# A vision layer on 32 images: the first image's embedding ahead of the weights' setup, hand-written first and last turns, and squared lengths spread by transfers

## The chip, the cores and the metric

One core of a Trainium2 chip runs the whole program. The time is the device time of one execution in microseconds. The core has five engines with instruction queues of their own: PE (TensorE, matrix products), DVE (VectorE), ACT (ScalarE), POOL (GpSimd) and SP (SyncE, which here only issues transfers). They wait for each other by semaphores that the kernel places by hand.

## What is computed

Each of the 32 images is cut into 441 patches of 768 values, embedded into 256 features, and then goes through one attention block, in which each token attends to its 32 nearest neighbours, and one block with 64 slices for each head:

```python
h = patches @ Wtok.T + btok                              # 441 x 256 for each image
# attention on x = layernorm(h), 8 heads of 64
x2 = sum(x * x, axis=-1)
d2 = x2[:, None] + x2[None, :] - 2 * x @ x.T             # without the diagonal
adj = the 32 smallest of each row of d2
attn = softmax(where(adj, q @ k.T / 8, -inf))
h = h + (attn @ v) @ Wout + bout
# slices on x = layernorm(h)
sw = softmax(((x @ Wx + bx) @ Wslice + bslice) / temp)   # 64 slices a head
token = sw.T @ (x @ Wfx + bfx) / sw.sum()
token = softmax((token @ Wq) @ (token @ Wk).T / 8) @ (token @ Wv)
h = h + (sw @ token) @ Wout2 + bout2
```

## The kernel before

**Tiles.** The 441 tokens lie in four blocks of 128 rows (the last holds 57). Products are taken with operands split into a high and a low float16 part (`split_product`, lines 571 to 573: three products for one); the embedding and a few small ones run in float32. ACT writes the high parts, DVE or POOL the low ones. The neighbours of a token come from `gram` (x @ x.T), of which DVE takes 2 * gram - x2 (`scalar_tensor_tensor`, line 1362); `neighbours` then takes the eight largest and strikes them out, four times (lines 1377 and 1379), and `masks` turns what was struck out into an additive mask.

**Turns.** `over_images` calls `body(Turn(n))` for n from -2 to 33 on each engine. In turn n five images are in work, by role: G = n+2 (embedding `tok`, layer norm), F = n+1 (gram, neighbours, first q, k and scores), B = n (scores, softmax, products with v), A = n-1 (projection, second layer norm, logits, `fxs`, slice tokens), Z = n-2 (attention between slice tokens, output). In the first and the last turns roles are empty and their calls are left out, but what remains keeps the order of the full turn. That order is written out by hand for each engine in its `body`, and differs from engine to engine.

**The softmax.** 14 steps an image, each of two tiles of 128x441: PE `score_step`, DVE `row_minima` (line 1289: adds the mask, takes the row's minimum), ACT `exps` (965), DVE `recips` (1296), ACT `high_probs` (976), POOL `low_probs` (1675 and 1681), SP `turn_probs` (transposes by DMA), PE `pv`.

**The slice path.** PE `logits`, DVE `logits` and `logit_sums` (reciprocals on line 1440), ACT `logit_exp`, POOL `slice_weights` (1755), ACT `high_sw`, POOL `low_sw` (1737), PE `tokens`, which waits for the last `low_sw`. `bias_h2` (1749) adds the last bias to the residual on POOL.

**PSUM.** `front` and `rest` are rings of two banks each. `front_slots` and `rest_slots` list which product takes the next slot in a turn, and a product waits until what stood in its bank before has been read.

**The layer norm and the squared lengths.** After the embedding DVE has the moments (`tok_moments`), POOL takes the root (`root1`, lines 1689 to 1695), ACT and POOL write the high and low part of z (`high_z`, `low_z`), and SP transposes them (`turn_z`). The squared length of a token is 256 times a 128x4 value per block, `x2row`. DVE needs it along the row, the same on all 128 partitions. POOL multiplies `x2row` into an identity (`squares`, line 1719: 128x512), PE multiplies that with a matrix of 256s (`norms`, line 653, in float32, in a slot of `front`), and ACT copies the bank to `x2` (line 1023).

**Setup.** SP issues all weights first (line 403), then the patches. PE waits for all weights (`consts_in`) and for DVE's first copies, multiplies some weights with each other (lines 555 to 563) and then waits for the whole setup. ACT writes the high parts of four weights (954 to 957), DVE the low parts and what comes of PE's products (1237 to 1272). Only then does the first `tok` begin.

## Time and profile before

| | us |
|---|---|
| three runs, median (lowest to highest) | 2746.0 (2745.36 to 2748.61) |
| the profiled execution | 2746.26 |
| its span, first to last instruction | 2744.4 |
| PE busy in the span | 2566.5 (94%) |
| DVE busy | 2354.4 (86%) |
| POOL busy | 2172.9 (79%) |
| ACT busy | 1915.2 (70%) |
| DMA, share of 16 engines | 75.2% |

The profile is one execution. PE's busy time counts products from start to modelled end; its clock ("PEclk") is what the chip granted, 1.00 being full. A row of a timeline begins with start and duration in us; "[1.76 <-DVE lrec L1440]" at its end is idle time of the engine ahead of it and what ended it. Turns are told apart by a product that occurs once in each: the one of line 653 for the squared lengths starts at 240.0, 320.0 and so on up to 2482.3.

### The profile page before, as it was taken

How to read it: one execution, taken by the hardware profiler on the slowest of the kernel's cores; microseconds unless marked ns; L12 is line 12 of the kernel's file. 1: busy time of each engine (PE TensorE's matmuls, PEld its weight loads, DVE VectorE, ACT ScalarE, POOL GpSimd, SP SyncE). 2: the span in 40 equal slices, each digit the busy share in tenths (PEclk: the TensorE clock that was granted, in tenths of full speed). 3: DMA queues.
4: the chain of work that ended last, by engine and by line, in shares of the span. 5: the costliest groups of instructions: out<-in, count | busy, mean ns of one | idle time of the engine just before them, and what ended most of it. 6: DMA issues, size and time to landing. Idle time of an engine off the chain costs nothing. (4 is left out here: it accounts for less than half of the span.)

```text
span 2744.4 us, 63811 instructions
## 1 busy us (share of the span) xinstructions
PE 2566.5 (94%) x19106; PEld 1559.5 (57%) x19106; DVE 2354.4 (86%) x6801; ACT 1915.2 (70%) x4325; POOL 2172.9 (79%) x2596
## 2 busy tenths in 40 slices
PE   3789999999999999999999999999999999999965
PEld 2345566656555665655566565566656556665533
DVE  3789999998999999899999989999999999998742
ACT  1477777777777777777777777777777777777642
POOL 1488888888888888888888888888888888888741
PEclk8899999999999999999999999999999999999986
DMA  3487877888787888788778877878887787887741
GB/s 117 85 148 142 142 140 143 152 145 138 142 143 142 140 152 145 138 144 141 142 140 152 146 138 142 142 140 143 152 145 139 138 144 141 144 151 125 117 82 28
DMA packets 1345816, 372.58 MB, mean 136 GB/s; under 512 B 1255200, under 2 KB 1344064, under 8 KB 1345472
## 3 DMA queue, kind: packets, MB, share of 16 engines
q1 hardware_dynamic: 1345472, 368.49, 75.2%
q8 instruction: 155, 2.54, 0.4%
q14 instruction: 189, 1.55, 0.2%
HBM read 56.07 MB, written 14.45 MB: 26 GB/s over the span
## 5 line engine op out<-in xcount | busy, mean ns | idle before, releaser
L1681 POOL TENSOR_TENSOR probs<-en,probs 128x441 f16<-128x441 f32 x896 | 914.4, 1043 | 124.0 <-ACT probs L976 119.5
L965 ACT ACTIVATE sm<-sm,nmx 128x441 f32<-128x441 f32 x896 | 583.9, 655 | 236.0 <-DVE nmx L1289 235.9
L1675 POOL TENSOR_SCALAR en<-sm,rec 128x441 f32<-128x441 f32 x896 | 584.1, 665 | 167.1 <-DVE rec L1296 167.1
L1289 DVE CUSTOM_DVE_ANT_0 sm<-scores,mask 128x441 f32<-128x441 f32 x896 | 515.9, 613 | 79.4 <-PE scores L603 29.2
L976 ACT ACTIVATE probs<-sm,rec 128x441 f16<-128x441 f32 x896 | 545.6, 656 | 53.3 <-DMA probsT<-probs 26.9
L646 PE MATMUL front<-wtok_s,patches 128*128 128x256 f32 x1536 | 367.8, 390 | 11.6 <-DVE bias_rows L1210 9.9
L646 PEld LDWEIGHTS front<-wtok_s,patches 128*128 128x128 f32 x1536 | 283.3, 191 | 86.1 <-issue 38.9
L1379 DVE MATCH_REPLACE8 score<-top,score 128x441 f32<-128x441 f32 x512 | 305.0, 605 | 0.0
L1377 DVE MAX8 top<-score 128x8 f32<-128x441 f32 x512 | 288.9, 607 | 1.2
L636 PE MATMUL rest<-probsT,v_h 128*64 128x441 f16 x2048 | 240.0, 355 | 13.9 <-DVE fx_l L1210 10.9
L571 PE MATMUL front<-zT,wqkv_h 128*128 128x441 f16 x512 | 181.0, 353 | 6.9 <-DVE q_l L1210 3.7
L572 PE MATMUL front<-zT,wqkv_h 128*128 128x441 f16 x512 | 179.5, 351 | 0.0
L573 PE MATMUL front<-zT,wqkv_l 128*128 128x441 f16 x512 | 179.4, 350 | 0.0
L1755 POOL TENSOR_TENSOR sw<-sw,lrec 128x512 f32<-128x512 f32 (+1 forms) x128 | 117.0, 935 | 69.2 <-DVE lrec L1440 69.2
L965 ACT ACTIVATION_READ_ACCUMULATOR sm<-sm,nmx 128x1 f32 x896 | 169.5, 189 | 0.0
L636 PEld LDWEIGHTS rest<-probsT,v_h 128*64 128x64 f16 x2048 | 112.2, 110 | 99.5 <-issue 47.3
L571 PE MATMUL rest<-wout_h,oT_h 128*128 128x256 f16 x512 | 139.6, 273 | 0.1
L573 PE MATMUL rest<-wout_h,oT_l 128*128 128x256 f16 x512 | 139.6, 273 | 0.0
L572 PE MATMUL rest<-wout_l,oT_h 128*128 128x256 f16 x512 | 139.6, 273 | 0.0
L603 PE MATMUL scores<-k_h,q_h 64*128 64x441 f16 x384 | 136.6, 356 | 1.7 <-DVE nmx L1289 1.6
L604 PE MATMUL scores<-k_h,q_h 64*128 64x441 f16 x384 | 136.6, 356 | 0.0
L1737 POOL TENSOR_TENSOR sw_hl<-sw,sw_hl 128x512 f16<-128x512 f32 (+1 forms) x128 | 131.3, 1036 | 6.1 <-ACT sw_hl L1017 6.0
(238 smaller groups left out, 7095.9 us busy)
## 6 DMA issues: line engine op xcount, KB each, us to landing
patches<-xt SPq DMA_DIRECT2D x96, 384.0 KB, 4.3
probsT<-probs SPq DMA_TRANSPOSE x1024, 3.3
patches<-xt SPq DMA_DIRECT2D x64, 192.0 KB, 3.4
out<-res SPq DMA_DIRECT2D x32, 384.0 KB
swT<-sw_hl SPq DMA_TRANSPOSE x128, 3.2
out<-res SPq DMA_DIRECT2D x32, 57.0 KB
probsT<-wqkv SPq DMA_DIRECT2D x1, 1024.0 KB, 6.2
probsT<-wout SPq DMA_DIRECT2D x2, 512.0 KB, 7.9
```

The lines of the kernel that those rows point to most:

```text
L571: mm(out_, lhs[0], rhs[0], start=first, stop=False)
L572: mm(out_, lhs[0], rhs[1], start=False, stop=False)
L573: return mm(out_, lhs[1], rhs[0], start=False, stop=last)
L636: last = mm(bank_[own, 0:TOKENS], v_[:, m, p * P + j * DH:p * P + (j + 1) * DH], probsT[:, 2 * (p % 2) + j, x * NT + m, 0:TOKENS], start=f ...
L646: last = mm(bank_[:, 0:E], patches[t % 2][:, k, :], wtok_s[:, k, :], start=(k == 0), stop=(k == KT - 1))
L965: A_(sm[n][:, 0:TOKENS], sm[n][:, 0:TOKENS], ACT.Exp, scale=-1.0, bias=nmx[:, n:n + 1], accum_out=den[:, n:n + 1]).then_inc(exp_done, 1)
L976: A_(probs[n][:, 0, 0:TOKENS], sm[n][:, 0:TOKENS], ACT.Copy, scale=rec[:, n:n + 1]).then_inc(high_done, 1)
L1289: V.tensor_tensor_reduce(out=sm[n][:, 0:TOKENS], in0=score_banks[n][:, 0:TOKENS], in1=mask[B.turn()][:, t, 0:TOKENS], scale=-SCALE, scalar ...
L1377: V.max(out=top8[:, i, :], in_=score[:, i, 0:TOKENS]).then_inc(knn_step, 1)
L1379: V.match_replace(out=score[:, i, 0:TOKENS], in_to_replace=top8[:, i, :], in_values=score[:, i, 0:TOKENS], imm_value=TAKEN).then_inc(knn_s ...
L1675: G_.tensor_scalar(en[j][:, 0:TOKENS], sm[n][:, 0:TOKENS], rec[:, n:n + 1], 1.0, ALU.mult, ALU.mult)\
L1681: G_.tensor_tensor(probs[n][:, 1, 0:TOKENS], en[j][:, 0:TOKENS], probs[n][:, 0, 0:TOKENS], ALU.subtract)\
```

## The change

- **Setup.** The embedding's weights and bias have a semaphore of their own (`first_in`) and are loaded first, then the first two blocks of patches, then all other weights. PE and DVE do the four `tok` of the first image, and DVE its moments, and only then their `setup()`. POOL and ACT wait for DVE's memsets alone (`setup_vec` 1) besides the weights; PE's first product with q or k weights waits for the whole setup. The product of the q and k matrices of the slices goes to a bank of the scores.
- **Squared lengths.** `norms` on PE and ACT, its slot in `front_slots` and `x2diag` are gone. POOL multiplies `x2row` by 256. SP writes its four columns into a line of DRAM (`line_x2`: four transfers of 128 values of 4 bytes) and then reads the line back to all 128 partitions (`spread_x2`: one transfer). DVE's first gram step waits for that.
- **First and last turns.** `over_images` calls `opening()` for turns -2 to 0 and `closing()` for turns 31 to 33; `body` runs for turns 1 to 30. On each engine both are lists of calls in an order of their own.
- **Order of the repeated turn.** On each engine some calls change places: on SP `load(G, 0)` goes ahead of `turn_z`, `turn_probs(A, 13)` ahead of `turn_sw(Z, 2)` and `store` behind `load(G, 2)`; on PE q 3 follows score steps 5 and 6, v 3 follows the outputs, `tok(G, 0)` and `tok(G, 1)` go ahead of pv 0 and pv 1, score step 13 goes ahead of q 1, and q 2, score steps 0 and 1 go ahead of pv 2; on POOL `bias_h2` goes from behind `low_probs(B, 9)` to behind `low_probs(B, 0)` of the next turn, `squares` to directly behind `root1`, and `slice_weights(A, 3)` behind `low_z(G, 0)`; on DVE among others row minima 3, `low_k(B, 2)` and `low_v(B, 0)` go some operations back and `recips(B, 11)` ahead of the first `logit_sums`; on ACT `fxs(A, 2)` goes to the next turn.

The diff, cut to its core:

```diff
-                       ("G", "tok", 3), ("F", "k", 1), ("F", "q", 1), ("G", "x2", 0), ("F", "q", 2)]
+                       ("G", "tok", 3), ("F", "k", 1), ("F", "q", 1), ("F", "q", 2)]
...
-        def over_images(body):
-
-            for n in range(-2, BATCH + 2):
+        def over_images(opening, body, closing):
+
+            opening()
+            for n in range(1, BATCH - 1):
                 body(Turn(n))
+            closing()
...
+            for t, dram in first_consts:
+                sp.dma_start(t, dram).then_inc(first_in, 16)
+            for t in range(2):
+                sp.dma_start(patches[t][:], xt[0][:, :, cols_of(t)]).then_inc(patches_in[t], 16)
             for t, dram in consts:
                 sp.dma_start(t, dram).then_inc(consts_in, 16)
...
+            def line_x2(G):
+                if G.back(1).exists():
+                    sp.wait_ge(x2_spread, G.back(1).count(16, 16))
+                sp.wait_ge(x2_placed, G.count(1, 1))
+                take_wait()
+                for t in T4:
+                    sp.dma_start(x2line[0:1, cols_of(t)], x2row[:, t:t + 1]).then_inc(x2_lined, 16)
+
+            def spread_x2(G):
+                if G.back(1).exists():
+                    sp.wait_ge(*front.gone("gram", G.back(1), NT - 1))
+                sp.wait_ge(x2_lined, G.count(16 * NT, 16 * NT))
+                take_wait()
+                sp.dma_start(x2[:, 0:TOKENS], x2line[0:1, 0:TOKENS].to_broadcast([P, TOKENS])).then_inc(x2_spread, 16)
...
                 if A is not None:
                     turn_probs(A, 11)
+                if F is not None:
+                    line_x2(F)
                 if Z is not None:
                     turn_sw(Z, 1)
+                if G is not None:
+                    load(G, 0)
                 if F is not None:
                     turn_z(F)
+                    spread_x2(F)
                 if A is not None:
                     turn_probs(A, 12)
+                    turn_probs(A, 13)
                 if Z is not None:
                     turn_sw(Z, 2)
-                if A is not None:
-                    turn_probs(A, 13)
...
-            pe.wait_ge(consts_in, 16 * len(consts))
-            pe.wait_ge(setup_vec, 2)
-
+            pe.wait_ge(first_in, 16 * len(first_consts))
+
+            def setup():
+                pe.wait_ge(consts_in, 16 * len(consts))
+                pe.wait_ge(setup_vec, 2)
...
+            def opening():
+                a, b, c = [Turn(n) for n in (-2, -1, 0)]
+                first, second, third = [Image(n) for n in (0, 1, 2)]
+                tok(a, first, 0)
+                tok(a, first, 1)
+                tok(a, first, 2)
+                tok(a, first, 3)
+                setup()
+                gram(b, first, 0)
+                gram(b, first, 1)
+                qk(b, first, "q", 0)
...
+                proj(a, pre, 3)
+                score_step(last, 8)
+                vals(a, last, 3)
+                qk(a, last, "k", 3)
+                score_step(last, 9)
+                pv(a, last, 0)
+                score_step(last, 10)
+                score_step(last, 11)
+                pv(a, last, 1)
+                score_step(last, 12)
+                logits(a, pre, 0)
+                logits(a, pre, 1)
+                logits(a, pre, 2)
+                score_step(last, 13)
+                logits(a, pre, 3)
...
                 pool.wait_ge(pool_root1_step, G.count(5, 5))
-                if G.back(1).exists():
-                    pool.wait_ge(*front.holds("x2", G.back(1), 0))
-                G_.tensor_tensor(x2diag[:], identf_s[:].unsqueeze(1).to_broadcast([P, NT, P]),
-                                 x2row[:].unsqueeze(2).to_broadcast([P, NT, P]), ALU.mult).then_inc(x2_placed, 1)
+                G_.tensor_tensor(x2row[:], x2row[:], width_s[:], ALU.mult).then_inc(x2_placed, 1)
...
                 if G is not None:
                     root1(G)
+                    squares(G)
                 if A is not None:
                     slice_weights(A, 2)
-                    slice_weights(A, 3)
                 if G is not None:
                     low_z(G, 0)
-                    squares(G)
-                if A is not None:
+                if A is not None:
+                    slice_weights(A, 3)
                     low_sw(A, 2)
```

## Rows read from the trace of the kernel before

**Rows 1.** Windows: us, busy PE, PEld, DVE, ACT, POOL, PE clock, DMA share, GB/s.

```profile
240.00:2482.30 2242.30, 2203.72 (x16690) 1347.05 (x16689) 2040.97 (x5909) 1666.92 (x3781) 1902.93 (x2269) 1.00 0.81 143
102.80:164.80 62.00, 52.55 (x324) 26.73 (x324) 50.02 (x148) 42.22 (x99) 46.23 (x58) 0.93 0.74 137
2641.30:2744.40 103.10, 62.11 (x402) 39.87 (x402) 29.48 (x79) 20.71 (x39) 17.00 (x19) 0.75 0.19 37
```

**Rows 2.** Waits of the whole span: us in total, times, longest us.

```profile
PE rest L571 <- POOL sw_hl L1737: 15.8, 30, 0.8
PE rest L571 <- DVE fx_l L1210: 14.6, 27, 1.0
```

**Rows 3.** Timeline of PE, late in one repeated turn: start, duration.

```profile
1280.09 1.01 PE L653 MATMUL front<-x2diag,width_s 128*128 128x441 f32 x2
1281.03 0.36 PE L603 MATMUL scores<-k_h,q_h 64*128 64x441 f16 x1
...
1287.32 0.36 PE L571 MATMUL front<-zT 128*128 128x441 f16 x1
```

**Rows 4.** Timeline of POOL in the same turn.

```profile
1257.28 2.36 POOL L1749 TENSOR_TENSOR h<-h,bout_s 128x1024 f32<-128x1024 f32 x1
...
1264.59 2.04 POOL L1755 TENSOR_TENSOR sw<-sw,lrec 128x512 f32<-128x512 f32 x2 [1.76 <-DVE lrec L1440]
...
1275.82 1.15 POOL L1725 TENSOR_TENSOR res<-zf,res 128x512 f16<-128x512 f32 x1 [0.38 <-ACT res L994]
...
1277.49 1.04 POOL L1719 TENSOR_TENSOR x2diag<-identf_s,x2row 128x512 f32<-128x512 f32 x1
...
1283.92 0.68 POOL L1737 TENSOR_TENSOR sw_hl<-sw,sw_hl 128x256 f16<-128x256 f32 x1
```

**Rows 5.** Issues of SP; landing of zT's, then of probs' transposes; bx_s: KB, us to landing.

```profile
1273.86 1.29 SPq L475 DMA_TRANSPOSE swT<-sw_hl  x1
1280.85 1.75 SPq L453 DMA_TRANSPOSE zT<-res  x1
...
DMA to landing us min/median/max: 4.3/4.3/5.5
...
DMA to landing us min/median/max: 2.6/3.3/6.3
...
bx_s<-bx SPq DMA_DIRECT2D x1, 2.0 KB, 3.6
```

**Rows 6.** Windows and timelines of the first 107 us.

```profile
0.00:8.00 8.00, 0.00 (x0) 0.00 (x0) 3.98 (x26) 1.28 (x1) 0.19 (x4) 1.00 0.72 223
70.50:106.04 35.54, 24.16 (x103) 14.58 (x103) 27.08 (x71) 5.50 (x10) 5.33 (x9) 0.88 0.10 25
...
19.67 1.91 ACT L954 ACTIVATE wqkv_h<-probsT 128x2048 f16<-128x2048 f32 x1 [17.67 <-DMA sw_hl<-wvT]
20.52 3.75 PE L555 MATMUL scores<-sw_hl,probsT 128*128 128x128 f32 x16 [20.52 <-DVE swT L1240]
...
26.20 2.10 PE L563 MATMUL rest<-probsT,sw_hl 128*128 128x256 f32 x8
...
30.16 0.29 DVE L1253 COPY wqk_s<-front 128x128 f32<-128x128 f32 x1
...
38.24 8.12 PE L646 MATMUL front<-wtok_s,patches 128*128 128x256 f32 x24 [9.94 <-DVE bias_rows L1210]
...
53.33 0.42 DVE L1340 TENSOR_TENSOR hX<-front,btok_s 128x256 f32<-128x256 f32 x1 [1.90 <-PE front L646]
...
54.77 0.32 DVE L1351 BATCH_NORM_AGGREGATE mv<-bn 128x2 f32<-128x6 f32 x3 [0.28 <-issue]
70.50 0.62 DVE L1362 SCALAR_TENSOR_TENSOR score<-front,x 128x441 f32<-128x441 f32 x1 [15.41 <-PE front L667]
...
106.04 0.62 DVE L1289 CUSTOM_DVE_ANT_0 sm<-scores,mask 128x441 f32<-128x441 f32 x1 [2.74 <-issue]
```

**Rows 7.** Timeline of POOL in turn 31.

```profile
2625.25 2.04 POOL L1755 TENSOR_TENSOR sw<-sw,lrec 128x512 f32<-128x512 f32 x2 [2.77 <-DVE lrec L1440]
```

More of the change, by code:

```diff
@@ L525, in body @@
                     load(G, 2)
+                if Z is not None:
+                    store(Z)
                 if B is not None:
@@ L529, in body @@
                     turn_z2(A)
-                if B is not None:
-                    turn_probs(B, 8)
                 if G is not None:
@@ new lines, in closing @@
+            def closing():
+                a, b, c = [Turn(n) for n in (BATCH - 1, BATCH, BATCH + 1)]
+                before, pre, last = [Image(n) for n in (BATCH - 3, BATCH - 2, BATCH - 1)]
+                turn_sw(before, 0)
+                turn_probs(pre, 11)
+                turn_sw(before, 1)
+                turn_probs(pre, 12)
+                turn_probs(pre, 13)
+                turn_probs(last, 0)
+                turn_sw(before, 2)
+                turn_probs(last, 1)
+                turn_sw(before, 3)
+                turn_probs(last, 2)
+                turn_probs(last, 3)
+                turn_probs(last, 4)
+                turn_probs(last, 5)
+                turn_probs(last, 6)
+                turn_probs(last, 7)
+                turn_z2(pre)
+                turn_probs(last, 8)
+                turn_probs(last, 9)
+                turn_probs(last, 10)
+                turn_probs(last, 11)
+                store(before)
+                turn_sw(pre, 0)
+                turn_sw(pre, 1)
+                turn_probs(last, 12)
+                turn_sw(pre, 2)
+                turn_probs(last, 13)
+                turn_sw(pre, 3)
+                turn_z2(last)
+                turn_sw(last, 0)
+                store(pre)
+                turn_sw(last, 1)
+                turn_sw(last, 2)
+                turn_sw(last, 3)
+                store(last)
@@ L886, in body @@
                     qk(turn, F, "q", 0)
-                if B is not None:
-                    pv(turn, B, 0)
                 if G is not None:
@@ L897, in body @@
                     score_step(B, 10)
-                    pv(turn, B, 1)
-                    score_step(B, 11)
                 if G is not None:
                     tok(turn, G, 1)
+                if B is not None:
+                    score_step(B, 11)
+                    pv(turn, B, 1)
                 if F is not None:
@@ L920, in body @@
                     fxs(turn, A, 1)
+                if B is not None:
+                    score_step(B, 13)
                 if F is not None:
@@ L1095, in body @@
                 if Z is not None:
-                    high_sw(Z, 3)
+                    fxs(turn, Z, 2)
+                if B is not None:
+                    high_q(B, 2)
                 if A is not None:
@@ L1533, in body @@
                     low_mix(Z, 0)
+                    low_mix(Z, 1)
+                if B is not None:
+                    row_minima(B, 5)
+                if F is not None:
+                    neighbours(F, 0, 4)
                 if B is not None:
@@ L1571, in body @@
                     recips(B, 7)
-                if G is not None:
-                    tok(turn, G, 0)
                 if F is not None:
@@ L1603, in body @@
                     logits(turn, A, [0, 1])
+                if B is not None:
+                    recips(B, 11)
+                if A is not None:
                     logit_sums(A, [0, 1])
+                if G is not None:
+                    tok(turn, G, 2)
                 if F is not None:
@@ L1764, in body @@
                     low_probs(B, 0)
+                if Z is not None:
+                    bias_h2(Z)
+                if B is not None:
                     low_probs(B, 1)
@@ L1810, in body, with opening @@
                     low_sw(A, 3)
-            over_images(body)
+            def opening():
+                a, b, c = [Turn(n) for n in (-2, -1, 0)]
+                first, second, third = [Image(n) for n in (0, 1, 2)]
+                root1(first)
+                squares(first)
+                low_z(first, 0)
+                low_z(first, 1)
+                bias_h(first)
+                root1(second)
+                squares(second)
+                low_z(second, 0)
+                low_z(second, 1)
+                bias_h(second)
+                low_probs(first, 0)
+                low_probs(first, 1)
+                low_probs(first, 2)
+                low_probs(first, 3)
+                low_probs(first, 4)
+                low_probs(first, 5)
+                low_probs(first, 6)
+                low_probs(first, 7)
+                low_probs(first, 8)
+                low_probs(first, 9)
+                low_probs(first, 10)
+                low_probs(first, 11)
+                root1(third)
+                squares(third)
+                low_z(third, 0)
+                low_z(third, 1)
+                low_probs(first, 12)
```

825 lines of the change are left out of this document (677 added, 148 removed), and 2 rows, old and new, of the table front_slots.

## The prediction

> **What bounds the kernel now.** I read the windows by stage first, then the waits of TensorE, then two timelines of one repeated turn, and last the first 106 us and the tail.
>
> A turn of the loop works on five images at once (roles Z, A, B, F, G). The windows [rows 1] show the 28 full turns from 240.0 to 2482.3: 2242.3 us, so 80.08 us each, with the clock at 1.00, the 2.4 GHz level. TensorE is busy 2203.7 of them: 78.70 us a turn, idle 1.38. VectorE is busy 72.9, GpSimd 68.0, ScalarE 59.5 a turn. So TensorE sets the pace, and only what it does or waits for counts. The waits [rows 2] say where most of its 1.38 us goes: 15.8 us in 30 times is the products of slice weights (`tokens`) waiting for GpSimd's last `low_sw`, 14.6 us in 27 times is `fxs` waiting for VectorE's `low_fx`. GpSimd is idle 12 us a turn, but not there: from 1264.59 to 1284.60 of one turn it works through with one gap of 0.38 us, and TensorE waits at its end [rows 4]. It is a second bound, right behind the first.
>
> At the two ends the windows show slack: the last 103.1 us have TensorE busy 62.1, at a granted clock of 0.75. In turn 0 VectorE is busy 50.0 of 62.0 us, TensorE 52.6 [rows 1]. The kernel does nothing for an image until 38.24 us, and VectorE begins its first neighbour search at 70.50 [rows 6].
>
> The profiled execution took 2746.26 us, its span 2744.4, so 1.9 us lie around it. That is 0.3 us above the median, 2746.0. I make the sum from 2746.3.
>
> **The change part by part.**
>
> *The embedding ahead of the setup.* By 8 us the loads moved at a mean of 223 GB/s, issue time included [rows 6]. Weights and bias of the embedding (768 and 128 KB) and two blocks of patches (384 KB each) are 1.70 MB: they are in at about 7.7 us, the first block at about 6. At the slow clock two blocks took 8.12 us (4.06 each) [rows 6], so two are done at about 14.3. The other weights, in at 19.67 before, come behind 768 KB more: at some 380 GB/s 2 us more, or 22. The third and fourth block are issued behind them and land at about 23.5 and 24.6. TensorE has cooled by then, so again 4.06 each: 31.6. Moments follow 1.8 us behind (before: VectorE was released by the last product at 53.33 and had its moments at 55.1 [rows 6]): 33.4. Now VectorE's setup starts, and TensorE's behind its first copies, at 34.2; it took 7.8 us (20.52 to 28.30): 42.0. VectorE then has its last part, from 30.16 to 38.19, 8.0 us: 50.1. Beside this root, high part, low part and transfer of the first image run; before, these and the first gram products filled the 15.4 us that VectorE waited ahead of 70.50 [rows 6]: here they are done at 48.8. So VectorE's setup comes last, and the first search starts at 50.2 in place of 70.50: **-20.3 us**. If the patches land 3 us later or the clock doesn't cool, it moves by 3 either way.
>
> *Opening order.* From 70.50 to the first row minima at 106.04 VectorE spent 35.5 us, 27.1 of them busy; 2.74 idle us stand right before that row [rows 6]: TensorE was held by the product for the squared lengths of the second image, which the new kernel hasn't got. I take 3 idle us for the 8.4: **-5.5** (0 to -7). Turn 0 has 12.0 idle us on VectorE [rows 1]; GpSimd, busy 46.2 us in it, keeps all its work but 0.8; the new order starts its steps at once and can't go below that plus a lead of some us, so turn 0 gives at most 9, and with turn 1 I take **-5** (0 to -9).
>
> *Squared lengths.* Removed: two fp32 products, 1280.09 to 1281.03, 0.94 us of TensorE each turn [rows 3]; GpSimd's 1.04 us product with the identity [rows 4], for which a 128x4 one of 0.20 comes (+0.08 between): 0.76 less; ScalarE's copy, on an engine with 20 idle us a turn. Added: five issues on SyncE. Four, of 128 values of 4 bytes, go ahead of `turn_sw(Z,1)`, `load(G,0)` and `turn_z`; before, SyncE was through with `turn_sw(Z,1)` at 1275.15 and then stood still until 1280.8 for the low part [rows 5]. At 0.4 to 0.6 us an issue they fit. The fifth goes behind `turn_z`, ahead of `turn_probs(A,12)` and all behind it: half a us, which `turn_probs(A,13)` gets back by passing `turn_sw(Z,2)` (1.3 us). VectorE's first gram step of the next turn waits for it.
>
> The cost of such a transfer isn't shown. The nearest is the 2 KB load of 128 pieces, 3.6 us to landing [rows 5]. At 3.6 the four have landed at 1280.2, 2 us before SyncE asks; the broadcast, issued at 1282.3, has until about 1288.3. The transpose of z takes 4.3 to 5.5, of probs 2.6 to 6.3 in that traffic. I take 4.5 us, so nothing; bounds 3 and 6.3, which is 0.3 over.
>
> *Repeated turn.* TensorE could lose 0.94, and its 1.38 idle us at most: floor 80.08 - 2.32 = 77.76. But `tokens` waits for GpSimd. Its chain from the reciprocals at 1264.59 to 1284.60 is 20.0 us [rows 4]. New: less 0.76, less the 0.38 gap, since `low_z` now comes behind the squares and its high part is ready: 18.9. `bias_h2` (2.36 us) leaves the stretch before it, where 1.76 us were idle anyway, for one behind `low_probs(B,0)`, where later waits take it up; it only leaves a longer gap. From `tokens` to the next reciprocals TensorE runs without a gap, on the same products; so the turn shrinks by 1.14, less 0.1 for a `recips` that now stands ahead of the sums: about 1.0. TensorE's side, with `score_step(13)` and `q1` between `fx1` and `fx2`, arrives at nearly the same point. **28 turns x -1.0 = -28 us.** Bounds: 0 and -2.3 a turn.
>
> *Other moves.* `load(G,0)` now is in transfer while z is transposed; `store` goes 11 us later, and who needs its buffer (ScalarE's `high_z` of two turns on) comes 30 us behind: nothing. VectorE's `low_k(2)`, `low_v(0)`, `low_mix(1)` move by up to 2 us and end, added up from its durations, within 0.3 us of where TensorE needs them: cover just enough, and 0.3 a turn each if not.
>
> *Closing.* Turn 30 waits for the z2 chain, which keeps its length: 0. In turn 31 GpSimd loses the 2.36 us of `bias_h2`, but it waits 2.77 us at the reciprocals [rows 7], so that there the z2 chain sets the time. Projection four products earlier, about 1.2 us; `bias_h2` and score steps 12 and 13 out of the way, about 2.3: **-3.5** (+2 to -10). The last 103.1 us are one serial chain in the same order.
>
> Sum: 20.3 + 5.5 + 5 + 28 + 3.5 = 62.3; 2746.3 - 62.3 = **2684 us**.
>
> **The rivals.**
>
> *The turn reaches TensorE's floor*: both waits vanish. For it: `fx2` gets 1.9 us more. Against: the chain of GpSimd. 28 x 2.3 = 64.4, 2746.3 - 34.3 - 64.4 = 2648.
>
> *A new wait takes the turn's gain.* z's transpose is issued at 1279.8, 1.4 us behind a 384 KB load; with landing 6.3 (probs' longest) in place of 4.3 it is there at 1286.1, and TensorE wants it at 1286.3 (now 1287.32 [rows 3]); with the tight low parts, 1 us a turn. 2746.3 - 34.3 = 2712.
>
> *The opening gives half*, because patches land late and VectorE's order waits for ScalarE: -15 for -31, 2700.
>
> *Slower: the trip over memory.* SyncE stands still at the broadcast until all four small transfers have landed. Their time L is free up to 5.7 us (1276.6 to 1282.3); beyond, all transposes behind and the first gram step are late by the excess. It outweighs the rest from 5.7 + 1.0 + 34.3/28 = 7.9 us. At L = 9, 3.3 - 1.0 a turn: 2746.3 - 34.3 + 64 = 2776. Against it: 3.6 us for 128 pieces.
> The Trainium skill, "DMA: Bandwidth & Descriptors", section "Specifications", says that a transfer under 512 B makes the DMA engine read, modify and write; its "Latency and other measured facts" puts an access of HBM at 0.2 us on average. An estimate by that page, 32 such writes for each of 16 engines one behind the other, is 6.4 us for L, 0.7 a turn lost. Whether the trace agrees can't be said: all its small pieces go the other way.
>
> **How the numbers follow.** Forecast 0.50, floor 0.13, new wait 0.18, half opening 0.13, slower 0.06. The range takes in the floor's and the new wait's price with the opening's bounds: 2648 to 2716. 0.2% is 5.5 us, about what a measurement can tell. Faster: all but the last and a sliver, 0.92; same 0.03; slower 0.05.
>
> **What would show it.** Right: VectorE's first gram step near 50 us, first row minima near 80; distance of turns near 79.1; TensorE busy about 77.8 of it; `tokens` still waiting for GpSimd; SyncE not waiting at the broadcast; last 103 us unchanged. Wrong: a wait of gram for z or for the broadcast, a gap before `v`, `outputs` or `logits` in every turn, a first search later than 55 us.

## The result, and the profile after

The changed kernel takes **2923.9 us** (median of 4 runs, 2920.7 to 2931.9) against 2746.3 for the kernel before in the same comparison: 1.065 times as long, 95% interval 1.063 to 1.067. The forecast was 2684, with a range up to 2716. Both the sign and the range are wrong.

The profiled execution has a span of 2921.6 us. These are its windows, with the columns of [rows 1]: the 28 turns from the first image's `tokens` to the 29th's, the last 103.1 us, and then four pieces of two microseconds in one turn.

```profile
238.60:2661.20 2422.60, 2239.68 (x16633) 1359.87 (x16634) 2031.17 (x5909) 1682.42 (x3753) 1883.24 (x2269) 0.97 0.80 135
...
2816.60:2919.70 103.10, 63.22 (x426) 40.82 (x421) 30.32 (x79) 21.57 (x41) 20.97 (x22) 0.77 0.21 43
...
1016.00:1018.00 2.00, 1.35 (x18) 0.72 (x16) 2.00 (x6) 1.48 (x5) 2.00 (x4) 1.00 0.62 34
1018.00:1020.00 2.00, 2.00 (x43) 1.89 (x40) 1.98 (x5) 2.00 (x6) 2.00 (x2) 1.00 0.51 26
...
1022.00:1024.00 2.00, 0.00 (x0) 0.00 (x0) 0.00 (x0) 0.00 (x0) 0.60 (x1) 0.68 1.12 182
1024.00:1026.00 2.00, 1.20 (x4) 0.59 (x5) 0.00 (x0) 0.00 (x0) 0.00 (x0) 0.50 0.96 202
```

A turn is 2422.6 / 28 = **86.52 us**, where it was 80.08 [rows 1]: +6.44 us, 180 us over the 28. The first image's `tokens` comes 6.0 us earlier (238.6 for 244.6), and what follows the 29th's takes 260.4 us for 257.5. So -6.0 + 180.3 + 2.9 = +177.2 us, the difference of the two spans. The whole loss is in the repeated turn. TensorE is idle 6.5 us of each (2422.6 less 2239.7 busy, over 28), where it was 1.38. From 1022 to 1024 no engine but GpSimd works. Between 1016 and 1020, with the DMA engines half busy, only 26 to 34 GB/s move, for 143 on average before. And the stall has a second price: TensorE's granted clock falls, to 0.50 when it works again at 1024 (its lower level, 1.2 GHz), and over the 28 turns it is 0.97 where it was 1.00. TensorE is busy 79.99 us a turn (2239.68 / 28), where it was 78.70 with the two products more.

TensorE's waits over the whole span say for what (us in total, times, longest):

```profile
PE front L667 <- DMA zT<-res: 151.1, 31, 11.4
PE rest L667 <- DMA z2T<-sw_hl: 23.4, 13, 14.2
PE front L742 <- DMA patches<-xt: 15.0, 2, 7.5
...
PE rest L667 <- POOL sw_hl L2331: 9.2, 14, 1.0
```

Its first product on the transposed z waits for the transpose: 11.4 us in the opening and 4.7 us a turn after it ((151.1 - 11.4) / 30), a wait that the turns of the kernel before don't have. The wait for GpSimd, first in [rows 2], is now in 14 turns only. SyncE's side of one turn (start, duration), and below it the landing of all z transposes:

```profile
1008.10 1.78 SPq L473 DMA_DIRECT2D x2line<-x2row  x4
1009.97 1.25 SPq L501 DMA_TRANSPOSE swT<-sw_hl  x1
1011.33 0.57 SPq L424 DMA_DIRECT2D patches<-xt  x1
1013.63 8.01 SPq L464 DMA_TRANSPOSE zT<-res  x1
1021.75 0.51 SPq L480 DMA_DIRECT2D x<-x2line  x1
1022.37 3.39 SPq L447 DMA_TRANSPOSE probsT<-probs  x2
...
L464 SPq DMA_TRANSPOSE zT<-res x32: 1916/8000/9474, 42.8 to 2657.3; - x32
...
DMA to landing us min/median/max: 5.8/11.6/13.6
```

The issue of the z transpose, 1.75 us in [rows 5], takes 8.01, and 8.00 in the median of 32. Its data is there 11.6 us after the issue began, where it was 4.3. My slower rival had SyncE standing at the broadcast's wait for the writes. It hardly ever does:

```profile
SPq L405 <- DMA x2line<-x2row: 7.3, 2, 4.5
```

That is 2 times in the whole span. It stands inside the issue one step ahead. The Trainium skill, "Perfetto Trace Analysis", section "DMA Instruction — HWDGE (DVE, Sync)", says that a DMA instruction's profiled time covers the making of its descriptors and not their data's way, and that engines may begin before all are made when their buffer is full. By that reading SyncE would be waiting here for room behind work that doesn't drain. The low rate in the windows agrees; no run shows it directly.

The opening: SyncE for the first image, one window, and VectorE:

```profile
38.34 1.76 SPq L473 DMA_DIRECT2D x2line<-x2row  x4
42.80 1.92 SPq L464 DMA_TRANSPOSE zT<-res  x1
49.25 0.33 SPq L480 DMA_DIRECT2D x<-x2line  x1
```

```profile
42.00:44.00 2.00, 0.00 (x0) 0.00 (x0) 1.97 (x3) 0.00 (x0) 2.00 (x2) 0.77 0.01 4
```

```profile
30.87 0.38 DVE L1742 BATCH_NORM_AGGREGATE mv<-bn 128x2 f32<-128x6 f32 x4
...
47.75 1.38 DVE L1598 TENSOR_TENSOR bias_rows<-sw_hl,bias_rows 1x512 f16<-1x512 f32 x2
52.52 0.62 DVE L1753 SCALAR_TENSOR_TENSOR score<-front,x 128x441 f32<-128x441 f32 x1 [3.40 <-PE front L757]
...
89.59 0.62 DVE L1680 CUSTOM_DVE_ANT_0 sm<-scores,mask 128x441 f32<-128x441 f32 x1 [1.33 <-issue]
```

Here no large load is under way, and of all transfers only z's own comes behind the four small writes. They are issued from 38.34 on; SyncE stands until they have landed and issues the broadcast at 49.25, **10.9 us** later. I had taken 4.5, with a bound of 6.3. It isn't the DMA engines' time that is long: from 42 to 44 us they are busy 1% of it, and the writes haven't landed. In the trace the pieces of 4 bytes take 9 ns each (median) and the 512 are through by 41 us, while the signals that they have landed come between 41.6 and 49.2.

### The profile page after: what moved, and what is told of

It is laid out like the page before. It is cut to its first block and busy times, and to the rows that moved or that the text cites. A ratio compares the mean times of both kernels' runs of the same rounds, so it can differ in the third digit from the quotient of the medians.

```text
span 2921.6 us, 63814 instructions
## 1 busy us (share of the span) xinstructions
PE 2603.6 (89%) x19042; PEld 1569.6 (54%) x19042; DVE 2348.8 (80%) x6801; ACT 1930.9 (66%) x4293; POOL 2156.6 (74%) x2596
## 5 line engine op out<-in xcount | busy, mean ns | idle before, releaser
L1218 ACT ACTIVATE probs<-sm,rec 128x441 f16<-128x441 f32 x896 | 559.8, 660 | 386.7 <-issue 241.4
L2270 POOL TENSOR_SCALAR en<-sm,rec 128x441 f32<-128x441 f32 x896 | 601.2, 684 | 238.3 <-DVE rec L1687 237.9
L1680 DVE CUSTOM_DVE_ANT_0 sm<-scores,mask 128x441 f32<-128x441 f32 x896 | 518.0, 612 | 35.7 <-POOL en L2270 14.1
L667 PE MATMUL front<-zT 128*128 128x441 f16 x256 | 113.3, 443 | 154.6 <-DMA zT<-res 151.1
L1753 DVE SCALAR_TENSOR_TENSOR score<-front,x 128x441 f32<-128x441 f32 x128 | 78.3, 613 | 193.8 <-PE front L757 192.3
L667 PE MATMUL front<-zT,wqkv_h 128*128 128x441 f16 x512 | 182.6, 357 | 11.4 <-DVE v_l L1598 6.1
L699 PE MATMUL scores<-k_h,q_h 64*128 64x441 f16 x384 | 137.3, 358 | 9.3 <-DVE nmx L1680 9.2
L1263 ACT ACTIVATE q_h<-front 128x441 f16<-128x441 f32 x128 | 67.8, 530 | 115.5 <-PE front L669 115.4
L668 PE MATMUL rest<-wout_l,oT_h 128*128 128x256 f16 x512 | 139.6, 273 | 0.0
```

The lines of the kernel that those rows point to most:

```text
L667: mm(out_, lhs[0], rhs[0], start=first, stop=False)
L668: mm(out_, lhs[0], rhs[1], start=False, stop=False)
L1218: A_(probs[n][:, 0, 0:TOKENS], sm[n][:, 0:TOKENS], ACT.Copy, scale=rec[:, n:n + 1]).then_inc(high_done, 1)
L1680: V.tensor_tensor_reduce(out=sm[n][:, 0:TOKENS], in0=score_banks[n][:, 0:TOKENS], in1=mask[B.turn()][:, t, 0:TOKENS], scale=-SCALE, scalar ...
L2270: G_.tensor_scalar(en[j][:, 0:TOKENS], sm[n][:, 0:TOKENS], rec[:, n:n + 1], 1.0, ALU.mult, ALU.mult)\
```

## The experiments

Four theories were to be told apart. **A**: the writes of 4 bytes to adjacent addresses take some 10 us and hold up what is queued behind them. **B**: the 384 KB load, moved ahead of the z transpose, is what that transpose waits for. **C**: the new order of calls costs the turn. **D or E**: it is the mere number of pieces, or the trip there and back. All runs are compared with the kernel before on the same chip; its medians there were 2745.2 to 2746.3.

**The changed kernel with the old product.**

```diff
-                if F is not None:
-                    line_x2(F)
...
-                    spread_x2(F)
...
+                if G is not None:
+                    norms(turn, G)
...
-                G_.tensor_tensor(x2row[:], x2row[:], width_s[:], ALU.mult).then_inc(x2_placed, 1)
+                G_.tensor_tensor(x2diag[:], identf_s[:].unsqueeze(1).to_broadcast([P, NT, P]),
+                                 x2row[:].unsqueeze(2).to_broadcast([P, NT, P]), ALU.mult).then_inc(x2_placed, 1)
```

TensorE's product stands behind `fxs(turn, A, 3)`, as before; ScalarE's copy behind `fxs(turn, Z, 2)`.

> The changed kernel, but the squared lengths are spread by the kernel before's product on TensorE and copy on ScalarE; no transfer goes through memory. Theory A (the 512 writes of 4 bytes are the cause: they hold the DMA rings for some 8 us of each turn, so SyncE stands 8 us in the issue of the z transpose and zT lands 12 us after it): the repeated turn falls back from 86.5 us to 78.5 to 80.1, the z transpose is issued in 1.8 us again, and the time is 2736 at most, from 2746.3 less the 6.0 us that the opening gained, and 2695 if the new order of calls gains the forecast's 1 us a turn as well: I take 2715. Theory B (load(G, 0) standing ahead of the z transpose is the cause): the load still stands there, so zT is still late and the time stays above 2870. Theory C (the new order of TensorE's calls costs the turn): also above 2870.

Measured: **2729.4 us**, 0.9939 (0.9924 to 0.9954) of the kernel before: faster, by 0.6%. Its windows from `tokens` to `tokens`, and its z transposes:

```profile
227.30:2472.90 2245.60, 2213.09 (x16688) 1339.64 (x16688) 2045.84 (x5909) 1695.55 (x3781) 1913.21 (x2269) 1.00 0.80 143
```

```profile
L462 SPq DMA_TRANSPOSE zT<-res x32: 1329/1918/3002, 44.8 to 2469.0; - x32
...
DMA to landing us min/median/max: 4.3/4.4/6.1
```

With the load still ahead of it and the calls in their new order, the z transpose is issued in 1.9 us and lands in 4.4. B and C fall as causes of the loss. A turn is 80.20 us, 0.1 more than before: the new order gains nothing there. Nearly all of the gain is in the opening (227.3 for 244.6).

**The load back behind the transposes.**

```diff
-                if G is not None:
-                    load(G, 0)
                 if F is not None:
                     turn_z(F)
...
                     turn_probs(B, 2)
+                if G is not None:
+                    load(G, 0)
```

> The changed kernel with one call of the repeated turn put back: load(G, 0), the 384 KB of patches, behind turn_probs(B, 2) instead of ahead of the z transpose. Theory A (the small writes hold the rings): the z transpose now stands right behind them and is still late, turn 85 to 88 us, 2900 to 2960 us. Theory B (the load in front of the z transpose): the turn falls to some 79 to 80 us and the time to 2720 to 2745. Both together, each with a share: between 2780 and 2860.

Measured: 2795.3 us, 1.0176 (1.0157 to 1.0195), in the range that I had given for both theories together. Waits of SyncE, and the z transposes:

```profile
SPq L405 <- DMA x2line<-x2row: 52.8, 30, 3.9
```

```profile
L464 SPq DMA_TRANSPOSE zT<-res x32: 1502/2016/8932, 44.3 to 2534.9; - x32
...
DMA to landing us min/median/max: 5.6/6.5/11.7
```

The issue is short again in most turns. Now SyncE stands at the broadcast, 1.8 us a turn, and issues it 10.1 us (median) after the first of the four writes. SyncE now stands where my slower rival had it, with L near 10 us. But the turn, 82.21 us, loses 2.5 against free transfers (79.70, below), and not the 4.3 of its L - 5.7. The load in front isn't the cause, but it makes the cost larger: its 384 KB are then queued between the slow writes and the z transpose. The loss against free transfers (2721.4, below) is 74 us here and 202.5 in the changed kernel.

**The transfers alone, in the kernel before.**

```diff
                     turn_probs(A, 11)
+                if F is not None:
+                    line_x2(F)
...
                     turn_z(F)
+                    spread_x2(F)
...
-                if G is not None:
-                    norms(turn, G)
```

ScalarE's copy and the filling of the diagonal are gone with the product.

> The kernel before with the squared lengths spread by the transfers and nothing else of the change: product, copy and the filling of the diagonal gone, four line writes ahead of the z transpose and the broadcast behind it, load(G, 0) in its old place, all calls in their old order. Theory A: the turn is about as long as in the changed kernel, 86.5 us, 2900 to 2950 us in all. Theory B: near the kernel before, 2735 to 2750. Theory C (order of TensorE's calls): 2735 to 2750.

Measured: 2931.2 us, 1.0667 (1.0646 to 1.0689). With the load and all calls in their old places the turn is 86.0 us. This edit by itself is the loss, 185 us; B and C predicted none.

```profile
L455 SPq DMA_TRANSPOSE zT<-res x32: 1508/2098/7409, 64.2 to 2665.0; - x32
...
DMA to landing us min/median/max: 5.8/8.2/10.2
```

Here, too, the load stands behind the z transpose, and yet the turn loses 5.9 us where the run before lost 2.5. One difference the traces show: with GpSimd's old order `squares` comes later, so the writes are issued 3.4 us ahead of z's transpose (median) and not 5.5, and z lands 8.2 us after its issue and not 6.5. How much of the rest is the old order of the other calls, no run separates.

**The four writes alone, which nobody reads.** This kernel and its variants start from the product run (2729.4), and add in 30 turns:

```diff
+            def spare_writes(G):
+                ...
+                for t in T4:
+                    sp.dma_start(spare[0:1, cols_of(t)], x2row[:, t:t + 1]).then_inc(spare_in, 16)
```

> The kernel of the product run, and in each of 30 turns the four line writes beside it, 4 x 128 elements of 4 bytes from x2row to consecutive addresses in memory, at the place where the changed kernel has them; nobody reads them, SyncE never waits for them but for those of the turn before. Theory A (the writes themselves): most of the loss is back, turn 84 to 87 us, 2860 to 2930. Theory E (not the writes, but that the broadcast waits for them: SyncE stands at the broadcast, or the line's way there and back): within 10 us of the product run, as SyncE's four issues of some 0.6 us are all that is added.

Measured: 2903.0 us, 1.0573 (1.0557 to 1.0588).

```profile
L472 SPq DMA_TRANSPOSE zT<-res x32: 1897/7493/8862, 44.7 to 2638.0; - x32
...
DMA to landing us min/median/max: 4.3/10.9/12.4
```

2 KB that nobody wants cost 173.6 us, 5.8 a turn. E falls: no wait for the line and no broadcast is in it. The z transpose lands 6.5 us later than in the product run, and the turn grows by nearly that.

**Where the writes go.** In three runs only the target changes: addresses 512, 64 and 16 bytes apart (the 128 in the diff is then 16 and 4), and in a fourth it is a tile in SBUF.

```diff
-        spare = nc.dram_tensor("spare", (1, NT * P), fp32, kind="Internal").ap()
+        spare = nc.dram_tensor("spare", (NT * P, 128), fp32, kind="Internal").ap()
...
-                    sp.dma_start(spare[0:1, cols_of(t)], x2row[:, t:t + 1])
+                    sp.dma_start(spare[cols_of(t), 0:1], x2row[:, t:t + 1])
```

> The kernel of the bare_writes run with one thing changed: the 512 elements of a turn go to addresses in memory that are 512 bytes apart instead of 4 bytes apart. The run before this one cost 2903.0 - 2729.4 = 173.6 us over 30 turns, 5.8 us a turn. Theory A1 (writes of 4 bytes into the same piece of memory have to follow one another): spaced, they go side by side, the loss falls to under 1 us a turn, 2735 to 2760. Theory A2 (each small write to memory costs its ring the same wherever it goes): as before, 2890 to 2915.

> The kernel of the bare_spaced run with addresses 64 bytes apart instead of 512. If writes only collide within 64 bytes or less: as bare_spaced, 2727 to 2735. If they collide within 512 bytes: eight share such a piece instead of 128, so the loss lies between bare_spaced and bare_writes, 2735 to 2900, and near the lower end if it goes by the writes that share a piece.

> The kernel of the bare_spaced run with addresses 16 bytes apart: 512 writes of 4 bytes, four of them in each 64 bytes. At 64 bytes apart they cost nothing, at 4 bytes apart 5.8 us a turn. If what collides is two writes into the same 16 bytes or less: 2727 to 2735. If it is two writes into the same 32 or 64 bytes: a loss is left, 2740 to 2900.

> The kernel of the bare_writes run with another target: the same four issues of 128 elements of 4 bytes, at the same place, go into two partitions of a tile in SBUF instead of to memory. Theories A1 and A2 (it is the writing to memory): under 0.5 us a turn is left of the 5.8, 2730 to 2745. Theory D (it is the number of small pieces, 512 of them ahead of the z transpose, whatever their target): 2870 to 2910.

Measured: 2730.0, 2729.0, 2730.6 and, to SBUF, 2733.7 us. All four lie within 5 us of the product run, and are 0.5 to 0.6% faster than the kernel before; at 512 bytes that is less than even A1 had expected (2735 at least). The z transposes at 16 bytes' distance, and the issues at 64 bytes':

```profile
L472 SPq DMA_TRANSPOSE zT<-res x32: 1721/2877/3725, 44.4 to 2468.3; - x32
...
DMA to landing us min/median/max: 4.3/4.8/7.2
```

```profile
spare<-x2row SPq DMA_DIRECT2D x4, 0.5 KB, 1.5
```

Once their addresses are 16 bytes or more apart, the same 512 writes of 4 bytes cost the kernel nothing. Each issue lands in 1.5 us at 64 and 512 bytes, 1.8 at 16, 2.0 in SBUF. From the first issue to the last landing of the four it is 2.8 us at 64 and 512 bytes and 3.7 at 16, for some 10 at adjacent addresses (medians over the turns). The diff also writes the target another way, 128 rows of one value instead of one row of 128; but in the traces every such issue has the same 128 pieces of 4 bytes, and where all landing signals are recorded, the same 16 of them, in the adjacent runs as in the spaced ones. D falls (number of pieces), and so does A2 (a small write to memory is dear wherever it goes); A1 is left. The Trainium skill, "DMA: Bandwidth & Descriptors", section "Specifications", states that below 512 B the DMA engine reads, modifies and writes. I had drawn an estimate of 6.4 us from it. By that estimate the spaced writes should be as dear as the adjacent ones, and the trace has all four landed in 2.8: it isn't the size alone that costs, but many such writes side by side.

**How many, and of what size.** Two kernels with the first two and the first one of the four issues, and one that writes the same 2 KB in one issue of 16-byte pieces:

```diff
-                for t in T4:
+                for t in range(2):
```

```diff
-                for t in T4:
-                    sp.dma_start(spare[0:1, cols_of(t)], x2row[:, t:t + 1])
+                sp.dma_start(spare[0, :].rearrange("(p t) -> p t", t=NT), x2row[:, :])
```

> The kernel of the bare_writes run with the first two of its four issues: 256 writes of 4 bytes to adjacent addresses a turn instead of 512. If each write costs its turn in a row of writes: half of the 8 us that the z transpose is late, of which what SyncE had to spare is off, so 1.5 to 2.9 us a turn, 2775 to 2815. If the cost is that of a full ring behind a fixed delay: 2880 to 2905.

> The kernel of the bare_writes run with only the first of its four issues: 128 writes of 4 bytes to adjacent addresses a turn. 512 of them cost 5.8 us a turn, 256 cost 4.7 us, and 128 pieces of 16 bytes at adjacent addresses cost nothing (bare_packed). If it is the count of adjacent small writes, whatever their size: nothing here either, 2727 to 2735. If it is the 4 bytes (each write shares its 16 or more bytes with others, which have to follow one another): half or more of the cost of 256, 2790 to 2850.

> The kernel of the bare_writes run with the same 2 KB put in the order of the partitions: one issue of 128 pieces of 16 bytes instead of four issues of 128 pieces of 4 bytes, to consecutive addresses in memory. If the cost goes by the count of pieces (theories A2 and D, or A1 with a cost for each write): a quarter of the 5.8 us, 1.5 us a turn, 2775; what of it lies in time that SyncE has to spare doesn't show, so 2735 to 2780. If writes under some size cost a fixed time however many there are: 2850 to 2905.

Measured: 2869.9 us with 256 writes, 2846.1 with 128, and 2731.3 with 128 pieces of 16 bytes, which is under both of the ranges that I had given for those (2735 to 2780, 2850 to 2905). Their landing:

```profile
spare<-x2row SPq DMA_DIRECT2D x30, 2.0 KB, 1.4
```

So 128 adjacent pieces of 16 bytes are free, and 128 adjacent pieces of 4 bytes cost 3.9 us a turn (116.7 / 30). It is the 4 bytes. But the cost hardly goes by their count: 3.9, 4.7 and 5.8 us for 128, 256 and 512. The z transposes of the run with 128:

```profile
L472 SPq DMA_TRANSPOSE zT<-res x32: 1942/6115/7632, 43.4 to 2585.6; - x32
...
DMA to landing us min/median/max: 4.3/9.6/11.2
```

They land 5.2 us late with 128 writes, 5.4 with 256 (9.8) and 6.5 with 512. My expectation for half the writes, 2775 to 2815, missed for that reason. Most of the stall is there with the first 128 writes: that one issue takes 8.4 us to land (median of the turns in which the trace has all its signals), where 16-byte pieces take 1.4. Why adjacent writes of 4 bytes land so late isn't visible in these profiles and stays open.

**The writes behind the z transpose.**

```diff
                     turn_probs(A, 11)
-                if F is not None:
-                    spare_writes(F)
...
                     turn_z(F)
+                    spare_writes(F)
```

> The kernel of the bare_writes run with its four line writes behind the z transpose instead of ahead of load(G, 0) and that transpose. If the loss comes through the late z transpose alone: it goes, 2729 to 2740. If the writes hold the rings for whatever comes next: the transposes of probabilities behind them are late instead; they are needed less soon, so between the two, 2760 to 2860; I take 2800.

Measured: 2937.7 us, 1.0703 (1.0688 to 1.0717), 35 us worse than ahead of it, and outside my range of 2760 to 2860. The issues of one turn:

```profile
1270.05 2.06 SPq L472 DMA_TRANSPOSE zT<-res  x1
1272.22 2.21 SPq L462 DMA_DIRECT2D spare<-x2row  x4
1274.53 7.55 SPq L447 DMA_TRANSPOSE probsT<-probs  x4
```

z's issue is short again (1.92 us in the median), and the stall falls on what is next, the probabilities: in this turn the landings that the trace has for the four are 8.5, 7.3 and 6.4 us, for 3.3 before. I had expected them to be needed less soon; they aren't.

**Free transfers.** What would the change bring if its transfers cost nothing? Here only the first image's lengths are spread, and the other 31 images take them too, so the neighbours chosen are not the right ones; the engines do the same work.

```diff
                 if F is not None:
-                    line_x2(F)
...
-                    spread_x2(F)
```

> The changed kernel without the transfers of the squared lengths for all images but the first: the 31 others take the first one's lengths, so the choice of neighbours is another; the work of the engines is that of the changed kernel. It is what the changed kernel would be if its transfers were free. The forecast had put that at a turn of 79.1 us, 2684 in all. The product run has 80.2 us a turn with the new order of calls, with 0.94 us more of TensorE's time and 1.0 us more on GpSimd. Theory F (the forecast's step on the turn holds: GpSimd's chain sets it, and 1.0 us less there is 1.0 us less a turn): 79.1 to 79.3 us, 2695 to 2702. Theory G (the turn isn't set there; something else, TensorE's hold-ups behind the new order, keeps it): 79.8 to 80.2 us, 2717 to 2729.

Measured: **2721.4 us**, 0.9909 (0.9894 to 0.9924). The transfers cost the changed kernel 2923.9 - 2721.4 = 202.5 us. And even free of them the forecast's 2684 is missed by 37. The windows with the columns of [rows 1], and TensorE's waits from 230 to 2462 us:

```profile
230.50:2462.10 2231.60, 2188.24 (x16633) 1333.63 (x16634) 2040.25 (x5909) 1681.98 (x3753) 1890.49 (x2269) 1.00 0.80 144
2616.40:2719.50 103.10, 61.93 (x408) 39.36 (x402) 30.31 (x79) 20.33 (x38) 19.64 (x21) 0.75 0.19 40
```

```profile
PE rest L662 <- POOL sw_hl L2326: 18.0, 28, 0.6
PE rest L727 <- DVE fx_l L1593: 10.3, 19, 0.6
PE front L737 <- DVE k_l L1593: 8.5, 11, 1.3
PE rest L662 <- DMA z2T<-sw_hl: 4.4, 7, 1.3
```

Against the changed kernel's 86.52 us a turn, these windows split the loss of 6.8: with the same 16633 products TensorE is idle 1.55 us a turn for 6.53, which is 5.0, and busy 78.15 for 79.99, which is 1.8, at a clock of 1.00 for 0.97. So over a quarter of the loss isn't waiting but working at the lower clock after the wait.

A turn is 79.70 us, 0.38 less than before, between the turns of F (79.1 to 79.3) and of G (79.8 to 80.2), and nearer to G, whose time it has. GpSimd's chain, by its rows in one turn:

```profile
1246.70 2.04 POOL L2344 TENSOR_TENSOR sw<-sw,lrec 128x512 f32<-128x512 f32 x2 [1.19 <-DVE lrec L1826]
...
1256.50 0.20 POOL L2309 TENSOR_TENSOR x2row<-x2row,width_s 128x4 f32<-128x4 f32 x1
...
1258.00 1.16 POOL L2314 TENSOR_TENSOR res<-zf,res 128x512 f16<-128x512 f32 x1 [0.30 <-ACT res L1231]
...
1261.08 1.16 POOL L2314 TENSOR_TENSOR res<-zf,res 128x512 f16<-128x512 f32 x1 [0.24 <-ACT res L1231]
...
1265.39 0.68 POOL L2326 TENSOR_TENSOR sw_hl<-sw,sw_hl 128x256 f16<-128x256 f32 x1
```

**A repaired version.** The line in the order of the partitions, 16 bytes a piece; VectorE reads it back with a stride.

```diff
-                for t in T4:
-                    sp.dma_start(x2line[0:1, cols_of(t)], x2row[:, t:t + 1]).then_inc(x2_lined, 16)
+                sp.dma_start(x2line[0, :].rearrange("(p t) -> p t", t=NT), x2row[:, :]).then_inc(x2_lined, 16)
...
-                V.scalar_tensor_tensor(out=score[:, t % 2, 0:TOKENS], in0=..., scalar=2.0, in1=x2[:, 0:TOKENS], ...)
+                V.scalar_tensor_tensor(out=head(score_), in0=head(bank_), scalar=2.0,
+                                       in1=x2[:, :, 0:NT - 1].rearrange("q p t -> q t p"), ...)
+                V.scalar_tensor_tensor(out=score_[:, TAIL0:TOKENS], ..., in1=x2[:, 0:LIVE, NT - 1], ...)
```

> The changed kernel with another layout of the line: one issue writes 128 pieces of 16 bytes (the four lengths of a partition side by side) instead of four issues of 128 pieces of 4 bytes; the broadcast brings 512 values in that order, and VectorE reads them with a stride, in two instructions for each row block instead of one (three column blocks, then the last 57 columns). By the theory (the changed kernel's loss is that of many 4-byte writes to adjacent addresses; the broadcast and SyncE's wait for the line are cheap): near the lengths_once run, 2721.4, with four more instructions a turn on VectorE, 2720 to 2735, which is faster than the kernel before. By its rival (what the changed kernel has beyond the bare writes is the trip itself: SyncE stands at the broadcast until the line has landed): 2745 to 2770.

Measured: **2732.8 us**, 0.9954 (0.9941 to 0.9966): faster than the kernel before by 0.5%, 191 us faster than the changed kernel, and in the range that I had given. The layout of a 2 KB line made 191 of the 202.5 us. The repaired kernel is 11 us behind free transfers, and its ratio to the kernel before can't be told from the product run's (0.9939, 0.9924 to 0.9954), so spreading by transfers brings nothing over the product here.

**Its broadcast two transposes later.**

```diff
                     turn_z(F)
-                    spread_x2(F)
                 if A is not None:
                     turn_probs(A, 12)
                     turn_probs(A, 13)
+                if F is not None:
+                    spread_x2(F)
```

> The kernel of the packed run with the broadcast two transposes later, behind turn_probs(A, 13), in the repeated turn. In the packed run the two transposes behind the broadcast land 6.5 and 5.9 us after their issue instead of 3.3. If those late landings are what the packed kernel has beyond the lengths_once run (2721.4): 2723 to 2729. If they are hidden, or the first row block then waits for the later broadcast: 2731 to 2745.

Measured: 2911.1 us, 1.0599. VectorE's wait in this run:

```profile
DVE score L1755 <- DMA x<-x2line: 151.4, 30, 5.5
```

I had expected at worst 2745. On SyncE the two transposes of probabilities wait for GpSimd, and the broadcast now stands behind those waits, so VectorE's first gram step waits 5.0 us a turn for it; the turn grows by 5.9 (178.3 / 30). No transfer is slow in this run (the z transpose lands in 4.4 us, the broadcast in 3.7): a step at that point that is 5 us late costs the turn all of that, whatever makes it late. And here too TensorE is granted 0.50 of its clock after the wait (from 1278 to 1282 us in one turn), so that the turn grows by more than the wait.

## Why the prediction was wrong, step by step

*The step that failed* is in "Squared lengths": "I take 4.5 us, so nothing; bounds 3 and 6.3". The four writes take 10.9 us in the opening, with no large load under way, and about 10 in a turn. I had taken the price from a load of 128 pieces, which reads from memory and writes each of its pieces to a partition of its own; no row of the trace had small pieces going to adjacent addresses in memory, and I used the bounds of the other direction as if they held for this one. The estimate beside it, 6.4 us, was nearer but of another mechanism. The chance of 0.06 for the slower rival followed from the same step. The range was also too narrow by the prediction's own bounds: with the turn's gain at 0 and the two terms of the opening order at their bound of 0, the sum is 2746.3 - 20.3 - 3.5 = 2722.5, above the 2716 given, and just there the run with free transfers came out (2721.4).

*The slower rival* had the cause, the writes, right. Its limit of 7.9 us rests on gains that didn't come, and no run tests it. Its formula at L = 10 would give 2746.3 - 34.3 + 28 x (10 - 5.7 - 1.0) = 2804. The run with the load put back, where SyncE does stand at the broadcast, took 2795.3, but that they lie so near is luck: the turn grew by 2.1 us and not by 3.3, and of the 34.3 us gained elsewhere about 6 came. For the changed kernel the formula fell short by 120 us, as it let only what SyncE issues after the broadcast be late. In fact all that is queued behind the writes is late at once, the load and z's transpose among them, and z's transpose is on the turn's chain: 7.3 us late, 6.8 us of turn against the free one (86.52 - 79.70), of which 5.0 are idle time of TensorE and 1.8 its lower clock. That a stall lowers the clock, no term and no rival of the prediction had. "`load(G,0)` now is in transfer while z is transposed", priced at nothing, costs nothing by itself (product run) and makes this worse (load_back against the changed kernel).

*The repeated turn*, -1.0 forecast. With free transfers -0.38. GpSimd's chain went from 20.01 us to 19.37 (1246.70 to 1266.07), a gain of 0.64 where I had 1.14: the product with the identity went as I said (0.20 in its place), but the 0.38 us gap didn't go; there are now two, of 0.30 and 0.24, as both low halves wait for ScalarE's high ones. `tokens` still waits for GpSimd in all 28 turns, as forecast. Of the 0.64 some 0.3 a turn is given back where TensorE waits for VectorE's low part of k, 8.5 us in 11 times, a wait that the turns of the kernel before don't have: the "cover just enough, and 0.3 a turn each if not" of my step on other moves. That the two come near 0.38 is arithmetic; no run separates them. With the product kept, its turn of 80.20 puts the worth of the new order by itself at nothing.

*The setup behind the embedding*, -20.3 forecast. VectorE's setup ended at 49.13, for 50.1 forecast, and its first gram step was at 52.52 for 50.2: -18.0. It was held by z's transpose, issued at 42.80 and landed at 49.8, 7.0 us, again behind the writes. In the repaired run it was at 50.27. This step holds in its mechanism and its sum, with two terms off in opposite ways: the moments were there at 31.25, for 33.4 forecast, and the last part of the setup took 10.5 us, for 8.0.

*Opening order and turns 0 and 1*, -10.5 forecast: nothing came. From the first gram step to the first row minima it took 37.1 us (35.5 before [rows 6]), and 35.7 with the product. From there to the first `tokens` it was 138.6 us before, 149.0 in the changed kernel, and 139.6 with the product. I had counted idle time of VectorE as time to be won, without a row that said what would fill it.

*Closing*, -3.5 forecast: what follows the 29th `tokens` takes 257.4 us with free transfers, for 257.5. The last 103 us are as before, as forecast.

With free transfers the sum would have been 14.1 (opening) + 10.7 (28 turns) = 25 us of gain, for 62 forecast. Two errors, then: a price of 202 us that I had at zero, and 37 us of gain that wasn't there: 17 in the turn, 17 in the opening, 3 in the closing.

## What to carry to other kernels

Before a small tensor goes through memory, look at the address pattern of its writes: four columns of 4-byte values written to adjacent addresses took 10 us and held up what was queued behind them, while the same bytes took 1.4 in 16-byte pieces and 3.7 at 16 bytes apart. Where the trace shows no transfer of that direction and piece size, its neighbours don't bound the cost; keep the range open above, and ask first what stands behind it in the same queue and how soon that is needed. And idle time on an engine is a gain only if a row says what releases it.

## What the runs showed of the hardware

- 128 writes of 4 bytes to adjacent addresses stall what follows nearly as long as 512 do: a z transpose 5.2 us late for 6.5.
- The DMA engines aren't busy meanwhile: 1% from 42 to 44 us of the changed kernel's opening, with the writes not yet landed.
- A stall of TensorE costs more than its length: in the changed kernel the granted clock is 0.50 right after it, and 1.8 of the 6.8 us that a turn loses are products that take longer.
- The step is between 4 and 16 bytes' distance: at 16 bytes apart 2730.6 us, adjacent 2903.0.
- The stall isn't booked on the transfer that causes it. The four issues take 1.78 us in all; the 8.01 us stand on the next transpose, and, with the writes moved behind it, on the one after.
- Two instructions of VectorE that read the line with a stride of 16 bytes take 0.86 and 0.25 us (medians) for the 0.61 of one without a stride; even so the repaired kernel is 191 us faster than the changed one.
